# One straight interleaved list for the head and the end, and separate orders for steady and late steps

## What was changed

The head (first attention, weights, steps 0 to 2) and the end (steps 15 to 18) become, on each of the four engines, one written list in which calls of different groups and steps alternate. The loop over steps 3 to 10 has a new order, `body`, and the loop over steps 11 to 14 another one, `late`. SyncE's order of DMAs is kept. Waits that stood ahead of a group move into the functions that need them (`s_const`, `s_ax`, `s_ones`, `s_tab`, `s_wlo`, `s_bf`, `s_wts`, `s_rot`). `masks`, `rest_of_w1`, `scale_w1` and `round_w1` hold, as functions, code that stood between the calls; the work itself is the same.

```diff
@@ walk @@
         LAST_NORM = DEPTH * BATCH - BATCH + 3
-        def ending(u):
-
-            return exists(u - 2) and not exists(u - 1)
-
-        def walk(eng, body, first=-1):
-
-            for u in range(first, FULL):
-                body(u, False)
+        def walk(eng, body, late):
+
             with eng.Fori(FULL, LAST_NORM) as u:
-                body(u, False)
+                body(u)
             with eng.Fori(LAST_NORM, STEPS - 1) as u:
-                body(u, True)
-            for u in range(STEPS - 1, STEPS + 3):
-                body(u, True)
+                late(u)
@@ TensorE, steady step @@
+            def body(u):
+                p, o, f = u - 1, u - 2, u - 3
+                transpose_q(p, 0)
+                transpose_k(p, 0)
+                transpose_o(o, 0)
+                transpose_p(o, 1, 0)
+                transpose_p(o, 1, 1)
+                project_o(o, 0)
+                scores(p, 0)
+                transpose_h2(f)
+                attend(o, 1)
+                ffn_up(f, 0)
+                ffn_up(f, 1)
+                ffn_up(f, 2)
+                transpose_q(p, 1)
+                project(u, 0, 0)
+                project(u, 0, 1)
+                project(u, 0, 2)
+                transpose_k(p, 1)
+                transpose_o(o, 1)
+                ffn_down(f)
+                project(u, 1, 0)
+                project(u, 1, 1)
+                project_o(o, 1)
+                transpose_p(p, 0, 0)
+                scores(p, 1)
+                transpose_p(p, 0, 1)
+                project(u, 1, 2)
+                attend(p, 0)
+                transpose_h(u + 1)
@@ TensorE, first part of the straight list @@
...
+            a_values(4)
+            a_transpose(7)
+            a_scores(6)
+            a_values(5)
+            a_scores(7)
+            a_values(6)
+            transpose_h(0)
+            project(0, 0, 0)
+            project(0, 0, 1)
+            project(0, 0, 2)
+            project(0, 1, 0)
+            project(0, 1, 2)
+            project(0, 1, 1)
+            transpose_h(1)
+            a_values(7)
+            project(1, 0, 0)
+            project(1, 0, 1)
+            project(1, 0, 2)
+            transpose_k(0, 0)
+            transpose_q(0, 0)
             shift_of_biases()
+            project(1, 1, 2)
+            scores(0, 0)
+            project(1, 1, 0)
+            transpose_q(0, 1)
+            transpose_h(2)
+            transpose_k(0, 1)
+            project(1, 1, 1)
+            transpose_p(0, 0, 1)
+            transpose_p(0, 0, 0)
...
@@ GpSimd, first part of the straight list @@
+            a_spread(0)
+            a_spread(1)
+            rotary_tables(0)
+            a_spread(2)
+            a_spread(3)
+            rest_of_wqkv(0, 0)
+            rest_of_wqkv(0, 1)
+            a_spread(4)
+            a_spread(5)
+            rotary_tables(1)
+            a_spread(6)
+            a_power(0)
+            a_spread(7)
+            rest_of_wqkv(0, 2)
+            add_rotated(0, 0, 0)
+            add_rotated(0, 0, 1)
...
@@ ScalarE, waits of round_hT and the steady step @@
-                    act.wait_ge(s_v_ps[1], n)
+                    for read in (s_q_ps, s_k_ps, s_v_ps):
+                        act.wait_ge(read[1], n)
+                copy_pT(o, 1, 1)
+                round_h2T(f)
+                gelu_of(f, (0,))
+                gelu_of(f, (1,))
+                gelu_of(f, (2,))
+                load_table(ACT.Exp, 2 * f + 1)
+                copy_qT(p)
+                exps(p, 0, 0)
+                squares_of(u, 0, 0)
+                squares_of(u, 0, 1)
+                copy_oT(o, 1)
+                exps(p, 0, 1)
+                copy_pT(p, 0, 0)
+                copy_v(u, 0)
+                squares_of(u, 1, 0)
+                squares_of(u, 1, 1)
+                copy_pT(p, 0, 1)
+                copy_v(u, 1)
+                exps(p, 1, 0)
+                exps(p, 1, 1)
+                copy_oT(p, 0)
+                round_hT(u + 1)
+                load_table(ACT.Gelu, 2 * o)
@@ VectorE, head @@
-            a_softmax(0)
-            dve.wait_ge(s_ones, 2)
-            dve.wait_ge(s_ax[0], 16)
-            dve.wait_ge(s_ax[1], 16)
-            a_values(0, A_PIECES[1][1])
-            a_softmax(1)
-            dve.wait_ge(s_ax[2], 16)
-            a_values(*A_PIECES[2])
-            for b in range(2, BATCH):
-                a_softmax(b)
-                if b == A_GROUPS[0][1] + 1:
-                    a_shares(0)
-                if b == A_GROUPS[0][1] + 2:
-                    a_statistics(0)
-                if b == A_GROUPS[0][1] + 3:
-                    a_normalize(0)
+            a_values(0, A_PIECES[1][1])
+            a_softmax(0)
+            a_values(*A_PIECES[2])
+            a_softmax(1)
+            a_softmax(2)
+            a_softmax(3)
+            a_softmax(4)
+            a_shares(0)
+            a_statistics(0)
+            a_softmax(5)
+            a_normalize(0)
+            a_softmax(6)
+            masks()
+            a_softmax(7)
+            rest_of_hT(0)
+            rotate(0, 0, 0)
+            rotate(0, 0, 1)
+            sum_squares(0, 0)
+            rotate(0, 1, 0)
+            rotate(0, 1, 1)
+            rest_of_hT(1)
+            sum_squares(0, 1)
             a_shares(1)
-            body(0, False)
+            rotate(1, 0, 0)
+            copy_kT(0, 0)
+            copy_qT(0)
+            rotate(1, 0, 1)
+            a_statistics(1)
+            sum_squares(1, 0)
+            row_min(0, 0)
+            a_normalize(1)
+            copy_kT(0, 1)
+            rotate(1, 1, 0)
+            rest_of_hT(2)
+            rotate(1, 1, 1)
...
@@ VectorE, steady step @@
+                rest_of_h2T(f)
+                row_min(p, 0)
+                gate(f, (0,))
+                gate(f, (1,))
+                invert_sums(o, 1)
+                gate(f, (2,))
+                normalize_o(o, 1)
+                rotate(u, 0, 0)
+                rotate(u, 0, 1)
+                copy_kT(p, 1)
+                add_ffn(f)
+                sum_squares(u, 0)
+                rotate(u, 1, 0)
+                add_attention(o, 1)
+                rotate(u, 1, 1)
+                invert_sums(p, 0)
+                row_min(p, 1)
+                statistics(o)
+                normalize_o(p, 0)
+                copy_qT(u)
+                copy_kT(u, 0)
+                sum_squares(u, 1)
+                normalize_h2(o)
+                copy_paT(p)
+                rest_of_hT(u + 1)
+                add_attention(p, 0)
@@ VectorE, old calls that the list stands in for @@
-            dve.wait_ge(s_rot, DEPTH * TILES * 4)
-            body(-1, False)
             a_shares(1)
-            body(0, False)
             shift_biases()
-            a_statistics(1)
-            body(1, False)
-            a_normalize(1)
-            walk(dve, body, 2)
+            walk(dve, body, late)
@@ VectorE, end of the straight list @@
+            norm_output(5)
+            gate(14, (0, 1))
+            add_attention(15, 1)
+            gate(14, (2,))
+            add_ffn(14)
+            statistics(15)
+            normalize_h2(15)
+            rest_of_h2T(15)
+            norm_statistics(6)
+            gate(15, (0,))
+            gate(15, (1,))
+            gate(15, (2,))
+            norm_output(6)
+            add_ffn(15)
+            norm_statistics(7)
+            norm_output(7)
```

More of the change, by code:

```diff
@@ new lines, in late @@
+            def late(u):
+                o, b = u - 2, u - LAST_NORM
+                add_rotated(u, 0, 0)
+                add_rotated(u, 0, 1)
+                inverse_norms(u, 0)
+                add_rotated(u, 1, 0)
+                normalize(u, 0, 0)
+                normalize(u, 0, 1)
+                add_bias(o)
+                deviation_of_output(b)
+                reciprocal_deviation(o)
+                inverse_norms(u, 1)
+                add_rotated(u, 1, 1)
+                normalize(u, 1, 0)
+                normalize(u, 1, 1)
@@ new lines, in _ @@
+            normalize(0, 0, 0)
+            normalize(0, 0, 1)
+            inverse_norms(0, 1)
+            normalize(0, 1, 0)
+            add_rotated(0, 1, 1)
+            normalize(0, 1, 1)
+            add_rotated(1, 0, 0)
+            add_rotated(1, 0, 1)
+            a_power(1)
+            inverse_norms(1, 0)
+            normalize(1, 0, 0)
+            normalize(1, 0, 1)
+            rest_of_w1(0)
+            rest_of_w1(1)
+            add_rotated(1, 1, 0)
+            add_rotated(1, 1, 1)
@@ new lines, in _ @@
+            add_rotated(2, 1, 1)
+            normalize(2, 1, 1)
+            walk(pool, body, late)
+            add_rotated(15, 0, 0)
+            add_rotated(15, 0, 1)
+            inverse_norms(15, 0)
+            normalize(15, 0, 0)
+            normalize(15, 0, 1)
+            add_rotated(15, 1, 0)
+            add_rotated(15, 1, 1)
+            deviation_of_output(4)
+            add_bias(13)
+            reciprocal_deviation(13)
```

(355 more changed lines are left out.)

347 lines of the change are left out of this document (92 added, 255 removed).

## The computation

```python
# x: (8, 256, 128); DEPTH = 2, HEADS = 8, DIM_HEAD = 64, WINDOW = 64, HID = 341
x = layernorm(x + dilated_attention(x))   # even tokens, segments of 128, 16 heads of 8
y = x
for l in range(2):
    h = shift_token(y)
    q, k, v = split(h @ wqkv[l])
    q, k = rotary_xpos(l2norm(q) * q_scale[l], l2norm(k) * k_scale[l])
    o = local_attention(q, k, v)          # each block of 64 sees itself and the block before
    y = y + o @ wo[l]
    h = layernorm(shift_token(y)) * ln_g[l] + ln_b[l]
    a, g = split(h @ w1[l] + b1[l])
    y = y + (a * gelu(g)) @ w2[l] + b2[l]
x = layernorm(x + y)
```

## Where the time went without the edit

| | us |
|---|---|
| time, median of 3 (lowest to highest) | 437.34 (436.63 to 437.37) |
| the profiled execution: its time / its span | 436.35 / 434.5 |
| busy in the span: TensorE (PE) | 380.1 (87%) |
| VectorE (DVE) | 356.6 (82%) |
| GpSimd (POOL) | 299.9 (69%) |
| ScalarE (ACT) | 298.6 (69%) |

### One profiled run, no edit

One profiled execution on the slowest core, in us unless ns is written; L12 is line 12 of the kernel. 1 busy time (PEld: TensorE's weight loads), 2 busy tenths in 40 slices (PEclk: granted clock), 3 DMA queues, 4 the chain that ended last, 5 costly groups with the idle time before them and its releaser, 6 DMA issues.

```text
span 434.5 us, 13221 instructions
## 1 busy us (share of the span) xinstructions
PE 380.1 (87%) x4450; PEld 318.6 (73%) x4450; DVE 356.6 (82%) x788; ACT 298.6 (69%) x909; POOL 299.9 (69%) x257
## 2 busy tenths in 40 slices
PE   8859579957899999999999999998989898989844
PEld 6646457636788888888797979797878787878733
DVE  2888647899798989898989898989898989895653
ACT  1755236815788888888888888878777787877611
POOL 5751195797869797887878787968686868784220
PEclk9986855986999999999999999999999999999978
DMA  5622020004121101112121112210202020202000
GB/s 173 223 54 40 2 72 2 25 2 111 45 56 37 54 36 54 61 34 78 33 60 42 48 42 90 73 50 32 72 30 72 30 72 30 63 32 64 20 6 25
DMA packets 25537, 23.29 MB, mean 54 GB/s; under 512 B 9595, under 2 KB 18469, under 8 KB 25509
## 3 DMA queue, kind: packets, MB, share of 16 engines
q1 hardware_dynamic: 25509, 22.93, 17.6%
HBM read 4.92 MB, written 1.05 MB: 14 GB/s over the span
## 4 chain that ended last, share of the span: by engine, by line
PE 46%; DVE 14%; issue 10%; POOL 7%; DMA 2%; SPq 2%; ACT 1%; DVEq 0%; POOLq 0%; ACTq 0%
PE banks L702 9%; PE banks L857 7%; PE banks L806 5%; PE banks L830 5%; PE banks L789 4%; PE banks L870 3%; PE banks L722 3%; PE banks L821 3%; DVE ss L1274 2%; DVE a_xn L1216 2%; PE banks L765 2%; POOL rnorm L519 2%; PE banks L737 2%; DVE rot_s L1260 2%; DVE o_sb L1319 2%
## 5 line engine op out<-in xcount | busy, mean ns | idle before, releaser
L519 POOL TENSOR_TENSOR rnorm<-ssf,minus_half 128x16 f32<-128x16 f32 x32 | 93.4, 2920 | 27.4 <-DVE ssf L1279 27.4
L1015 ACT ACTIVATE probs<-banks,smin 128x128 f32<-128x128 f32 x256 | 90.3, 373 | 9.2 <-DVE smin L1286 9.1
L511 POOL TENSOR_TENSOR qrot<-rot_c,rot_s 128x512 f32<-128x512 f32 x32 | 40.8, 1276 | 48.1 <-DVE rot_s L1260 48.1
L1015 ACT ACTIVATION_READ_ACCUMULATOR probs<-banks,smin 128x1 f32 x256 | 55.0, 215 | 0.0
L1007 ACT ACTIVATE squares<-banks 128x512 f32<-128x512 f32 x64 | 38.5, 601 | 18.8 <-DVE rot_s L1260 17.5
L702 PE MATMUL banks<-wqkv_hi,hT_hi 128*128 128x512 f32 (+1 forms) x96 | 44.6, 465 | 7.2 <-ACT V_next L1038 2.7
L1056 ACT ACTIVATE probsT<-banks 128x512 f32<-128x512 f32 x48 | 28.9, 602 | 28.9 <-PE banks L789 28.9
L1257 DVE TENSOR_TENSOR rot_c<-banks,rot_tab 128x512 f32<-128x512 f32 x64 | 43.9, 685 | 4.2 <-PE banks L702 4.2
L1260 DVE TENSOR_TENSOR rot_s<-banks,rot_tab 128x512 f32<-128x512 f32 x64 | 43.6, 681 | 0.0
L806 PEld LDWEIGHTS banks<-V,probsT 128*64 128x64 f32 x512 | 32.8, 137 | 12.4 <-issue 5.9
L511 POOL TENSOR_TENSOR krot<-rot_c,rot_s 128x512 f32<-128x512 f32 x32 | 41.3, 1290 | 0.0
(11 more groups left out here) (130 smaller groups left out, 1127.1 us busy)
## 6 DMA issues: line engine op xcount, KB each, us to landing
V<-V_next SPq DMA_DIRECT2D x32, 256.0 KB, 2.3
Vmix<-V_next SPq DMA_DIRECT2D x16, 128.0 KB, 2.4
Vmix<-V SPq DMA_DIRECT2D x16, 128.0 KB, 2.4
wqkv_sb<-in_L_ffn_wqkv_dram SPq DMA_DIRECT2D x2, 768.0 KB, 9.3
xs<-X SPq DMA_DIRECT2D x12, 128.0 KB, 2.0
out_dram<-wqkv_sb SPq DMA_DIRECT2D x8, 128.0 KB, 1.9
x_parts<-x_parts SPq DMA_DIRECT2D x16, 56.0 KB, 2.1
X<-in_L_ffn_w_dram SPq DMA_DIRECT2D x2, 341.0 KB, 7.4
```

Source lines behind the costliest of these rows:

```text
L511: nc.gpsimd.tensor_tensor((qrot, krot)[which][t][:, :], rot_c[t][:, which, :], rot_s[t][:, which, :], ALU.add).then_inc((s_qrot, s_krot)[w ...
L519: nc.gpsimd.tensor_tensor(rnorm[t][:, :], ssf[t][:, :], minus_half[:, :], ALU.pow).then_inc(s_rnorm[t], 1)
L1015: last = nc.scalar.activation(probs[t][:, h, :], bank_s[:, half, P * (h % 4):P * (h % 4) + P], ACT.Exp, bias=smin[t][:, h:h + 1], scale=-1 ...
```

## On the chip

Change in run time: -4.2%.

| | before | after |
|---|---|---|
| time, median, us (lowest to highest) | 437.36 (436.63 to 437.86) | 419.38 (416.08 to 420.58) |
| ratio, 95% interval | | 0.9578 (0.9522 to 0.9634) |
| the profiled execution: span, us | 434.5 | 417.7 |

The account below looks back on a forecast made before the run. The prediction took waits to bound the head and a nearly full TensorE the steady steps. Gains of 9 + 1.6 + 2.8 + 1.6 = 15.0 us from 437.3 us gave 422 us, range 411 to 434.

Parts of the forecast that it names:

- The head: Start to about 104 us: moving the normalizing block early and starting step 0 during attention fills idle time, gaining 9 us.
- The steady steps: Loop steps of 20.68 us with TensorE nearly full: a gain of 0.2 us a step, 1.6 us for eight.
- The late steps: Four later loop steps of 22.10 us: half of their 1.42 us excess is gained, 2.8 us for four.
- The end: The last stretch of the kernel, where TensorE idles much: it may give 1.6 us.
- The ceiling of the prediction: Most to win in the head: about VectorE's 10.67 idle us plus 3.24 us of exposed DMA, 13.9 us.
- The way to a slower kernel: Twelve loop steps each gain a 1 us wait, the head gives only 7 us: 442 us; chance of slower 0.13.

## Looking back

### Why the prediction was right, and which of its terms were off

**Direction and size.** 422 us were forecast with a range of 411 to 434 us, and 419.38 us were measured. The main cause is the interleaved head: with the new head alone, and the old orders in both loops and at the end, the kernel took 426.16 us against 437.48 us, 11.3 of the 18.0 us. The first feed-forward product of step 3, which marks the end of the head, starts at 117.48 us before, at 107.32 us with the new head alone and at 106.06 us with the whole change. TensorE is kept busier in the head, and from 30 to 110 us its granted clock is higher, 0.81 against 0.72. The clock is not the whole of it: at the same mean clock of 0.951 an execution before had a span of 433.8 us, one with the new head alone 424.6 us.

That the sum of 15.0 us came within 3 us of the measured 18.0 us is in part luck: the head and the end gave more than forecast, the loop steps less.

**The head, forecast at 9 us.** It gave 11.3 us by the kernel with the new head alone. The prediction said that the work stays and moves into VectorE's idle time, first of all the block that normalizes the second part of the stream, with its DMA. Three things were to be corrected.

First, the block does not keep its length. Before, it runs beside GpSimd's work on the rotations and then on the weights. VectorE's and then GpSimd's timeline of the kernel before (start, us, engine, line, operation):

```profile
91.77 0.34 DVE L1216 TENSOR_SCALAR a_xn<-a_y,a_mv,a_rstd 128x128 f32<-128x128 f32 x1
...
93.01 1.66 DVE L1216 TENSOR_SCALAR a_xn<-a_y,a_mv,a_rstd 128x128 f32<-128x128 f32 x1
94.60 1.66 DVE L1216 TENSOR_SCALAR a_xn<-a_x,a_mv,a_rstd 128x128 f32<-128x128 f32 x1
```

```profile
92.97 1.62 POOL L585 TENSOR_TENSOR w_lo<-X,w_hi 128x682 fp32r<-128x682 f32 x1
94.56 1.61 POOL L585 TENSOR_TENSOR w_next_lo<-X,w_next_hi 128x682 fp32r<-128x682 f32 x1
```

The same operation takes 0.34 us, or 1.66 us when it starts 0.04 us behind a GpSimd operation of 1.62 us and ends with it. The ten lasted 10.7 us (87.99 to 98.69 us), and 4.3 us after the change (71.14 to 75.47 us), where a power of GpSimd runs beside the first eight. The Trainium skill, page "SBUF — State Buffer", section "Who interferes with whom", says that a VectorE `tensor_scalar` in a two-port mode and a GpSimd instruction contend for a shared port pair, and that whoever issues second blocks until the first is done. By that rule the subtractions block the block, and this trace agrees: 1.66 us beside 1.62 us. In which mode the operation runs, no trace shows; the rows alone carry the reading.

Second, the place of the block does not pay by itself. With the block moved early in the old orders, the kernel took 436.53 us against 437.48 us, 0.95 us less. The next serial piece stood right behind: GpSimd's five subtractions on the weights from 96.35 to 103.31 us, between steps 1 and 2. With both moved it took 434.36 us against 437.11 us, 2.75 us less. The same block put late in the new list costs 6.7 us (426.08 against 419.38 us): there it holds back the DMAs of V that SyncE issues behind the stream, 98.20 instead of 92.51 us, and step 3's feed-forward starts 5.4 us later. The five subtractions put back into one piece in the new list cost 1.1 us (420.52 us), some 2.5 us at equal clock. The ceiling of the prediction, VectorE's 10.67 idle us in two stretches and 3.24 us of exposed DMA, was not exceeded, but filling that idle time with the block alone gave 0.95 us: further work had to move with it.

Third, the other 8.2 us (from 434.36 us with both pieces moved to 426.16 us with the whole new head) come from the rest of the interleaving. Of these the overlap of step 0 with the first attention was measured in the new list: with the last attention batch finished first, the kernel took 422.94 us, 3.6 us more. The remaining 4.6 us, if such parts add up, would be the mixing of steps 0 to 2; step 2's first projection starts at 81.1 instead of 91.0 us. This was not undone by itself and is argued, not shown.

**The steady steps, forecast at 1.6 us.** This term had the wrong sign. The step takes (251.44 - 106.06) / 7 = 20.77 us, before 20.68 us, so eight steps lost 0.7 us where a gain of 0.2 us a step was expected from closing gaps on TensorE. Busy time in the middle of the loop, first before, then after the change (stretch, its length, then busy us and operations of PE, PEld, DVE, ACT and POOL, granted clock, DMA share, GB/s):

```profile
205.00:245.00 40.00, 38.85 (x486) 33.59 (x485) 35.45 (x75) 32.99 (x106) 32.57 (x26) 1.00 0.15 46
```

```profile
205.00:245.00 40.00, 39.58 (x482) 33.64 (x481) 35.28 (x75) 32.77 (x101) 31.73 (x25) 1.00 0.14 43
```

The listed waits of TensorE on VectorE there, 1.0 us, are gone, but its busy time in the same 40 us rose by 0.73 us, and a step holds the same products. So a gap closed on a nearly full engine was not a gain here; why the same products took more time was not settled.

The new order pays in another place that the prediction had no term for: where the loop takes over from the head. With the new head and end but the old loop orders the kernel took 425.42 us, 6.0 us more (5.1 us at the same mean clock of 0.954). From 95 to 105 us TensorE then works 6.98 us, after the change 9.09 us. The old order asks early in step 3 for the normalized rows of step 0's feed-forward, and TensorE waits 1.4 us for them; after the change no such wait is listed.

**The late steps, forecast at 2.8 us.** The direction held, the size was 0.5 us a step instead of 0.7: 22.15 us (66.44 / 3) became 21.64 us (64.93 / 3), 1.5 us for the three steps from 11 to 14. Half of their excess over the steady step was assumed, a third was gained.

**The end, forecast at 1.6 us.** This term was too small: the end gave 3.45 us in the traces (85.28 to 81.83 us from step 14's feed-forward on). The new end by itself shows there as 3.2 us, 82.61 against 85.85 us, both with the new head and the old loops. The medians of the two kernels differ by less, 425.42 against 426.16 us; at the same mean clock of 0.966 their spans are 420.6 and 423.2 us, 2.6 us.

**The way to a slower kernel** did not come: no loop step gained a wait of 1 us, the steady step is longer by 0.09 us.

What stays open: of the 6.0 us that the old loop orders cost, the stretches behind step 3 explain 0.3 us (steady), 1.5 us (late) and 0.8 us (the end). The rest, some 3.4 us if these parts add up, would lie ahead of step 3's feed-forward, where TensorE's wait of 1.4 us was seen. How it divides between the order of the step and one VectorE call of the head that had to move with it was not separated.

### What to carry to other kernels

When one long piece stands on the chain of waits, look for the second piece that would end at the same place: here moving the first alone gave 0.95 us of the head's 11.3 us. In the head of a software pipeline let the first steps' work into the setup and into each other, and put short VectorE operations beside GpSimd work that does not hold them up. In the loop, where TensorE is busy 97% of the time, a new order can remove its waits and still give nothing, while the first loop step has to fit the end of the head. Where the granted clock differs between executions, compare executions of equal mean clock before adding up stretches of two traces.

### What the runs showed of the hardware that was not expected

A VectorE operation of 0.34 us is held up by some GpSimd operations and not by others: it takes 1.66 us beside a subtraction of 128x682 elements, but keeps 0.34 us beside a power of 128x16 elements that lasts 2.94 us (79.03 to 81.97 us, with the block early in the old orders). The page "SBUF — State Buffer" of the Trainium skill has the pair held for the whole GpSimd instruction; with the power the measurement differs, and the measurement decides.

The time of one kernel goes with its mean granted clock: four executions of the changed kernel had spans of 414.3, 417.5, 417.7 and 418.8 us at mean granted clocks of 0.969, 0.953, 0.954 and 0.949. In the profiled one of 417.7 us the clock is below full from 30 to 90 us and in the last slice of the page. So 4.5 us lie between executions of the same program, a quarter of the gain, and one trace of such a head is not its median.
